# Silu from ScalarE's own function, a stacked mask tile and two-sequence units in a two-layer linear-attention kernel

### What does this kernel compute?

```python
xn = layernorm(x, scale, bias)
q, k, v = xn @ Wq + bq, xn @ Wk + bk, xn @ Wv + bv
# layer 0: k = -inf and v = 0 where mask0 == 1;  layer 1: k += (1 - mask1) * -1e6, v *= mask1
q = softmax(q, over the channels of a head)      # 16 heads in layer 0, 8 in layer 1
k = softmax(k, over the 128 rows)
attn = einsum('bhse,bhsd->bhed', k, v)
y = einsum('bhtd,bhed->bhte', q, attn)
scale, shift = split(silu(cond) @ W_emb + b_emb, 2)         # a scale and a shift for each sequence
h = silu(layernorm(y, g2, b2) * (1 + scale) + shift) @ W_out + b_out
x = x + h
```

### What was edited?

- Silu: `film` is one activation with the function Silu for each sequence, from the bank into `h_t`; `u_t`, `tanh_t` and VectorE's `silu` go. `yn` and `h_t` have four buffers, and in ScalarE's order the `film` of up to three units stand without an exponential between them. The silu of the conditioning stays with tanh.
- Masks: the parts of a mask lie at partitions 0, 32 and 64 of one tile, `mask_stack`; a matmul of 128 columns for each sequence picks its rows with a broadcast column of `pick`. The clearing on ScalarE and the five DMAs from `mparts` go.
- Units: 18, of sizes 2, 2, 4 x 7 in layer 0 and 4 x 7, 2, 2 in layer 1.
- Off GpSimd: `ekn_t` of units 14 to 17 (VectorE scales `attn` by `k_rsum` instead) and `y_norm` of units 16 and 17 (VectorE).
- Setup: the output bias comes by a DMA that repeats it; the weight load is split into q, k, v and out; the folding of layer 0's weights is split into q, k and v; TensorE's warming matmuls (`turn`) go; the film columns of both layers are made together.
- All engines have a new order.

```diff
-UNITS = [(l, f, G) for l in (0, 1) for f in range(0, NSEQ, G)]
+SIZES = ((2, 2) + (4,) * 7, (4,) * 7 + (2, 2))
+UNITS = [(l, sum(SIZES[l][:i]), n) for l in (0, 1) for i, n in enumerate(SIZES[l])]
...
+ELSEWHERE = {"yadj": {"dve": (16, 17)}, "z": {"dve": (16, 17)}}
+KEYS_ON_POOL = 14
+DEEP = 4
...
-        mask_rows = [sb(f"mask_rows{l}", [128, NSEQ * T], BF16) for l in (0, 1)]
+        pick = sb("pick", [128, NSEQ], BF16)
+        mask_stack = [sb(f"mask_stack{l}", [128, T], BF16) for l in (0, 1)]
...
-        yn = two("yn", [128, G, 128])
-        u_t = two("u_t", [128, 512])
-        tanh_t = two("tanh_t", [128, 512])
-        h_t = two("h_t", [128, 512])
+        yn = [sb(f"yn{p}", [128, G, 128]) for p in range(DEEP)]
+        h_t = [sb(f"h_t{p}", [128, 512]) for p in range(DEEP)]
...
-            load_x(0)
-            sp.dma_start(w_raw[:, 0], weights[:, 0]).then_inc(w_in[0], 16)
-            load_x(1)
-            sp.dma_start(cond_sb[:, :], cond).then_inc(cond_in, 16)
-            load_x(2)
-            load_mask_rows(0, 0)
+            load_x(0)
+            load_w(0)
+            load_x(1)
+            load_x(2)
+            sp.dma_start(bias_row[0:1, 1], bias_of(1)).then_inc(brow_in[1], 16)
+            sp.dma_start(cond_sb[:, :], cond).then_inc(cond_in, 16)
+            for p in range(3):
+                sp.dma_start(mask1_f[32 * p:32 * p + 32, :], mask1.rearrange("b t one -> b (t one)")
+                             ).then_inc(mask_in[1], 16)
+            load_x(3)
...
 def y_norm(u):                                   # GpSimd
-                wait(pool, "zt", u - 1)
+                wait(pool, "zt", u + 1 - DEEP)
...
+            def y_norm_dve(u):
+                p, n = u % 2, UNITS[u][2]
+                wait(dve, "yrstd", u + 1)
+                wait(dve, "ystat", u + 1)
+                wait(dve, "zt", u + 1 - DEEP)
+                for i in range(n):
+                    last = nc.vector.tensor_scalar(yn[u % DEEP][:, i, :], y_sb[p][:, one(i)], y_stat[p][:, i, 0:1],
+                                                   y_rstd[p][:, i:i + 1], ALU.subtract, ALU.mult)
+                last.then_inc(S["z_dve"], 1)
...
-            def silu(u):
-                p = u % 2
-                wait(dve, "th", u + 1)
-                wait(dve, "out", u - 1)
-                nc.vector.scalar_tensor_tensor(out=wide(h_t[p], u), in0=wide(tanh_t[p], u), scalar=1.0,
-                                               in1=wide(u_t[p], u), op0=ALU.add, op1=ALU.mult).then_inc(S["h"], 1)
...
 def film(u):                                     # ScalarE
-                wait(act, "h", u - 1)
+                wait(act, "out", u + 1 - DEEP)
                 for i in range(n):
                     col = l * NSEQ + f + i
-                    last = nc.scalar.activation(u_t[u % 2][:, one(i)], b_v[:, one(i)], ACT.Identity,
+                    last = nc.scalar.activation(h_t[u % DEEP][:, one(i)], b_z[:, one(i)], ACT.Silu,
                                                 bias=film_b[:, col:col + 1], scale=film_a[:, col:col + 1])
-                last.then_inc(S["u"], 1)
+                last.then_inc(S["h"], 1)
...
-            def tanh(u):
-                wait(act, "u", u + 1)
-                nc.scalar.activation(wide(tanh_t[u % 2], u), wide(u_t[u % 2], u), ACT.Tanh).then_inc(S["th"], 1)
...
+            x_adjust(0); first_table(); x_adjust(1); x_high(0); high_weights(0, QK); x_adjust(2); cond_tanhs()
+            high_weights(0, VV); q_max_copy(0); x_high(1); k_exp(0); q_exp(0); x_adjust(3); v_copy(0); q_max_copy(1)
+            x_high(2); v_copy(1); q_exp(1); ek_copy(0); k_exp(1); x_adjust(4); q_max_copy(2); x_adjust(5)
+            ek_copy(1); x_high(3); k_exp(2); v_copy(2); q_exp(2); x_high(4); y_adjust(0); q_max_copy(3); ek_copy(2)
+            k_exp(3); x_adjust(6); q_exp(3); film(0); y_adjust(1); ek_copy(3); v_copy(3); q_max_copy(4); x_high(5)
+            film(1); k_exp(4); y_adjust(2); q_exp(4); x_adjust(7); v_copy(4); x_high(6); k_exp(5); ek_copy(4)
+            x_adjust(8); q_max_copy(5); film(2); q_exp(5); y_adjust(3); v_copy(5); x_high(7); k_exp(6); v_copy(6)
+            ek_copy(5); high_weights(1, QKV); q_max_copy(6); y_adjust(4); k_exp(7); q_exp(6); ek_copy(6); x_high(8)
+            film(3); x_adjust(9); x_adjust(10); q_max_copy(7); film(4); q_exp(7); y_adjust(5); v_copy(7); ek_copy(7)
+            k_exp(8); q_max_copy(8); x_high(9); y_adjust(6); film(5); q_exp(8); x_high(10); k_exp(9); v_copy(8)
+            ek_copy(8); x_adjust(11); y_adjust(7); q_max_copy(9); k_exp(10); q_exp(9); film(6); x_adjust(12)
+            q_max_copy(10); ek_copy(9); x_adjust(13); v_copy(9); x_high(11); y_adjust(8); film(7); q_exp(10)
+            v_copy(10); x_high(12); k_exp(11); ek_copy(10); film(8); q_max_copy(11); q_exp(11); y_adjust(9)
+            k_exp(12); v_copy(11); q_max_copy(12); x_adjust(14); ek_copy(11); x_high(13); film(9); x_adjust(15)
+            q_exp(12); ek_copy(12); v_copy(12); y_adjust(10); x_high(14); q_max_copy(13); k_exp(13); q_exp(13)
+            y_adjust(11); film(10); ek_copy(13); x_adjust(16); y_adjust(12); v_copy(13); q_max_copy(14); x_high(15)
+            film(11); k_exp(14); q_exp(14); v_copy(14); y_adjust(13); ek_copy(14); k_exp(15); film(12); x_adjust(17)
+            x_high(16); v_copy(15); ek_copy(15); q_max_copy(15); film(13); q_exp(15); y_adjust(14); k_exp(16)
+            v_copy(16); q_max_copy(16); x_high(17); ek_copy(16); q_exp(16); film(14); q_max_copy(17); y_adjust(15)
+            k_exp(17); v_copy(17); q_exp(17); ek_copy(17); film(15); film(16); film(17)
...
                 ps = wide(b_k, u)
-                mm(ps, mask_pick[:, :], mask_rows[l][:, f * T:(f + n) * T], start=True, stop=False)
-                mm(ps, w_hi[:, l, K], wide(xh_t[p], u), start=False, stop=False)
+                mm(ps, w_hi[:, l, K], wide(xh_t[p], u), start=True, stop=False)
                 mm(ps, w_lo[:, l, K], wide(xh_t[p], u), start=False, stop=False)
+                for i in range(n):
+                    mm(b_k[:, one(i)], pick[:, f + i:f + i + 1].broadcast_to([128, 128]), mask_stack[l][:, :],
+                       start=False, stop=False)
```

More of the change, by code:

```diff
@@ L123, in cond_attention @@
         x_in = [sem(f"x_in{g}") for g in range(FIRST[1])]
[L124 to L129, removed]
+        w_in, wout_in, mask_in, brow_in = (
+            [sem(f"{n}{l}") for l in (0, 1)] for n in ("w_in", "wout_in", "mask_in", "brow_in"))
+        vec_in, emb_in, cond_in, obias_in = (
+            sem(n) for n in ("vec_in", "emb_in", "cond_in", "obias_in"))
+        setup = ("ones ident shapes0 shapes1 pool_link consts pick valid_raw cond_half cols shift cond_tanh "
+                 "cond_silu cond_cols dve_link cols_ps cond_ps film_ps film table")
         R = {n: sem("r_" + n) for n in setup.split()}
-        RL = {n: [sem(f"r_{n}{l}") for l in (0, 1)] for n in "shift fold_ps w_fold w_hi w_lo ob film mask_zero".split()}
+        RL = {n: [sem(f"r_{n}{l}") for l in (0, 1)] for n in "mask fold_ps w_fold w_hi w_lo ob".split()}
         names = ("xsums xstat xadj xrstd xnorm xt xh xl qm qmax qmaxt qmaxT qc eq k kmax kexp krsum ekn ekt ek "
-                 "v vs kv at y qrsum ynorm ysums ystat yadj yrstd z zt u th h out res dout")
+                 "v vs kv at y qrsum ynorm ysums ystat yadj yrstd z zt h out res dout")
         S = {n: sem("s_" + n) for n in names.split()}
+        S.update({f"{n}_{e}": sem(f"s_{n}_{e}") for n in ELSEWHERE for e in ELSEWHERE[n]})
         def wait(eng, name, units):
-            if units > 0:
-                eng.wait_ge(S[name], units)
+            left = max(units, 0)
+            for e, which in ELSEWHERE.get(name, {}).items():
+                there = len([u for u in which if u < units])
+                left -= there
+                if there:
+                    eng.wait_ge(S[f"{name}_{e}"], there)
+            if left:
+                eng.wait_ge(S[name], left)
         def of(u):
@@ L164, in by_seq, with cols_of, fold_of, bias_of @@
             return ap.rearrange("p (b d) -> p b d", d=128)
+        b_z = b_v
+        QK, VV, QKV = slice(0, 2), slice(2, 3), slice(0, 3)
+        def cols_of(parts):
+            return slice(parts.start * 128, parts.stop * 128)
+        def fold_of(l, parts):
+            if parts == VV:
+                return b_kv[:, 0:128]
+            return (y_bank[0] if l == 0 else b_out)[:, cols_of(parts)]
         y_bank = [flat(b_y[:, 0:2, :]), flat(b_y[:, 2:4, :])]
+        def bias_of(l):
+            return vectors[l, 0:3].rearrange("v d -> (v d)").unsqueeze(0)
         block = ctx.enter_context(nc.Block())
@@ L177, in load_x, with load_w, load_w_out, store @@
                 sp.dma_start(slots(u), rows(x, u)).then_inc(x_in[u], 16)
[L179 to L184, removed]
-            load_x(0)
-            sp.dma_start(w_raw[:, 0], weights[:, 0]).then_inc(w_in[0], 16)
-            load_x(1)
-            sp.dma_start(cond_sb[:, :], cond).then_inc(cond_in, 16)
```

(99 more changed lines are left out.)

341 lines of the change are left out of this document (161 added, 180 removed).

### What does the profiler show before the change?

The page is one execution under the profiler, slowest core; times in us unless marked ns, Lnnn a source line. Parts: engine busy times, 40 slices in busy tenths (PEclk is TensorE's granted clock), DMA queues, the critical chain, the costliest instruction groups (busy, mean ns, idle before and its releaser), DMA issues.

```text
span 143.9 us, 3845 instructions
## 1 busy us (share of the span) xinstructions
PE 129.9 (90%) x1085; PEld 104.9 (73%) x1085; DVE 123.4 (86%) x446; ACT 113.0 (78%) x384; POOL 120.8 (84%) x246
## 2 busy tenths in 40 slices
PE   6997699999999999999999799999998999795560
PEld 2335487779788877979788697887887888694450
DVE  3796699999999999999999889999995978968531
ACT  1954779989778987999789699999797989837630
POOL 7397589999999999999999999999999992994500
PEclk9999999999999999999999999999999999999999
DMA  4507910000000000000000000000000220202242
GB/s 146 167 5 247 301 41 2 2 0 0 5 7 2 5 0 0 7 0 0 2 0 5 2 0 7 0 2 0 5 0 0 75 77 0 75 5 73 75 139 79
DMA packets 9319, 5.61 MB, mean 39 GB/s; under 512 B 604, under 2 KB 8912, under 8 KB 9298
## 3 DMA queue, kind: packets, MB, share of 16 engines
q1 hardware_dynamic: 9168, 5.32, 12.4%
q10 hardware_dynamic: 130, 0.05, 0.1%
HBM read 3.23 MB, written 2.10 MB: 37 GB/s over the span
## 4 chain that ended last, share of the span: by engine, by line
POOL 46%; PE 15%; DVE 13%; issue 12%; DMA 6%; ACT 2%; SPq 2%; POOLq 0%; DVEq 0%; ACTq 0%
POOL yn L258 14%; POOL ekn_t L267 11%; POOL xn L242 8%; POOL y_rstd L250 7%; POOL x_rstd L234 6%; DMA xs<-in_x_dram 6%; PE b_out L831 3%; DVE y_sums L479 2%; DVE h_t L448 2%; DVE x_sums L393 1%; DVE y_sb L469 1%; DVE xl_t L417 1%; PE b_y L806 1%; PE b_kv L792 1%; ACT mask_rows L545 1%
## 5 line engine op out<-in xcount | busy, mean ns | idle before, releaser
L258 POOL TENSOR_SCALAR yn<-y_sb,y_adj,y_rstd 128x128 f32<-128x128 f32 x64 | 29.5, 474 | 1.4
L596 ACT ACTIVATE u_t<-b_v,film_b,film_a 128x128 f32<-128x128 f32 x64 | 24.1, 464 | 7.3 <-PE b_v L814 7.2
L242 POOL TENSOR_SCALAR xn<-xs,x_adj,x_rstd 128x128 f32<-128x128 f32 x64 | 28.6, 460 | 1.3
L267 POOL TENSOR_SCALAR ekn_t<-ek_t,k_rsum 128x128 f32<-128x128 f32 x64 | 24.0, 392 | 5.3 <-DVE k_rsum L455 5.2
L605 ACT ACTIVATE ek_t<-b_k,k_nmax 128x128 f32<-128x128 f32 x64 | 22.8, 382 | 0.9 <-DVE k_nmax L434 0.8
L234 POOL TENSOR_TENSOR x_rstd<-x_adj,neg_half 128x4 f32<-128x4 f32 x16 | 17.2, 1076 | 2.9 <-ACT x_adj L553 2.7
L806 PE MATMUL b_y<-attn,eq_t 128*128 128x144 f32 (+1 forms) x128 | 18.4, 287 | 0.0
L250 POOL TENSOR_TENSOR y_rstd<-y_adj,neg_half 128x4 f32<-128x4 f32 x16 | 16.5, 1033 | 2.1 <-ACT y_adj L553 2.1
L831 PEld LDWEIGHTS b_out<-w_raw,h_t 128*128 128x128 f32 x128 | 16.8, 192 | 0.5
L831 PE MATMUL b_out<-w_raw,h_t 128*128 128x128 f32 x128 | 16.9, 275 | 0.0
L806 PEld LDWEIGHTS b_y<-attn,eq_t 128*128 128x128 f32 x128 | 16.5, 190 | 0.4
(11 more groups left out here) (130 smaller groups left out, 360.6 us busy)
## 6 DMA issues: line engine op xcount, KB each, us to landing
xs<-in_x_dram SPq DMA_DIRECT2D x8, 256.0 KB, 5.1
out_dram<-xs SPq DMA_DIRECT2D x8, 256.0 KB, 2.3
w_raw<-in_weights_dram SPq DMA_DIRECT2D x2, 256.0 KB, 3.8
w_emb<-in_emb_w_dram SPq DMA_DIRECT2D x1, 512.0 KB, 3.9
mask_rows<-mparts SPq DMA_DIRECT2D x5, 8.0 KB, 1.8
cond_sb<-in_cond_dram SPq DMA_DIRECT2D x1, 32.0 KB, 3.7
vec_rows<-in_vectors_dram ACTq DMA_DIRECT2D x1, 10.0 KB
bias_row<-in_vectors_dram ACTq DMA_DIRECT2D x1, 4.0 KB
```

The lines of the kernel that those rows point to most:

```text
L242: last = nc.gpsimd.tensor_scalar(xn[p][:, i, :], slots(u)[:, i, :], x_adj[p][:, 0, i:i + 1], x_rstd[p][:, i:i + 1], ALU.add, ALU.mult)
L258: last = nc.gpsimd.tensor_scalar(yn[p][:, i, :], y_sb[p][:, one(i)], y_adj[p][:, 0, i:i + 1], y_rstd[p][:, i:i + 1], ALU.add, ALU.mult)
L267: last = nc.gpsimd.tensor_scalar(ekn_t[p][:, one(i)], ek_t[p][:, one(i)], k_rsum[p][:, i:i + 1], 1.0, ALU.mult, ALU.mult)
L596: last = nc.scalar.activation(u_t[u % 2][:, one(i)], b_v[:, one(i)], ACT.Identity, bias=film_b[:, col:col + 1], scale=film_a[:, col:col + 1])
```

### How long did it take before?

| | |
|---|---|
| median of 3 runs | 146.85 us (145.35 to 146.9) |
| the profiled execution | 145.65 us, span 143.9 us |
| TensorE, matmul / weight load | 129.9 us (90%) / 104.9 us (73%) |
| VectorE | 123.4 us (86%) |
| GpSimd | 120.8 us (84%) |
| ScalarE | 113.0 us (78%) |
| mean granted TensorE clock | 0.999 |

### What did the forecast say?

The prediction took GpSimd to bound the kernel from 40 to 120 us, with ScalarE joining it after the change. It summed 146.85 - 3.5 (start) - 3.8 (end) + 3 (middle) = 142.5 us, range 137 to 150.

### What happened to the run time?

Slower: a run takes 3.5% more time than it did.

| | before | after |
|---|---|---|
| median | 146.85 us (145.35 to 146.9, 4 runs) | 151.61 us (151.08 to 151.94, 4 runs) |
| ratio after / before | | 1.035, 95% interval 1.027 to 1.042 |
| profiled execution | 145.65 us, span 143.9 us | 151.31 us, span 149.4 us |

A forecast was written before the change was run, and what follows sets the result against it.

The forecast's parts named there:

- 21 alternations at 1.28 us: ScalarE: Silu between exponentials in eleven groups, +27 us of table loads; separate tables held nine in ten.
- 126 us of ScalarE busy: ScalarE's whole busy time after the change: 113.0 - 17.6 + 27 + 4 us, the 4 for two more units.
- strongest rival: ScalarE: each alternation costs twice the load's 1.28 us, 153 us busy, about 160 in all; slower by over 1% got 0.18.
- +3 us for the middle: Middle: ScalarE joins GpSimd as the bound, two loads a group hold up k, q and v; +3 us.
- -3.5 us for the start: Start: the clearing (1.81 us) and mask-row stores leave the chain, the first unit's arithmetic halves; -3.5 us.
- the end: From the last yn to the end, 8.65 us: two sequences without tanh_t and h_t need about half; -3.8 us.
- GpSimd to be what binds the kernel before: From 40 to 120 us the kernel before is bound by GpSimd, whose work the chain of waits almost wholly follows.
- -4.7 - 1.8 + 4.2 = -2.3 us: GpSimd's load: 12 sequences' ekn_t leave (-4.7 us), four yn leave (-1.8), four more roots come (+4.2).

The follow-up runs named there:

- the kernel without switches: The changed kernel with the function Tanh in place of Silu in film, one table load instead of 22: 145.01 us, ratio to before 0.992.

### Why was the prediction wrong?

**The main cause.** Silu and Exp need different tables on ScalarE, and the changed order alternates between them 21 times. Each load takes 1.283 us, 26.9 us in all, and makes ScalarE the busiest engine, with 87.2 us of the 90 between 40 and 130 us. With a function of Exp's own table (Tanh) in Silu's place, and nothing else changed, the kernel took 145.0 us in place of 151.6, a ratio to before of 0.992 (0.988 to 0.995) in place of 1.035 (1.027 to 1.042). So 4.3%, about 6.3 us, hang on the loads. All else that the change does, which had to pay for them, brought 0.8%, and that includes the 10.4 us of tanh on ScalarE and the 11.2 us on VectorE that fell away with the old silu.

**The loads were forecast, and their count and price were right.** The prediction had 21 alternations at 1.28 us and 126 us of ScalarE busy; the trace has 22 loads with the first and 125.3 us. The Trainium skill, "ScalarE: Activation LUTs", section "Table sets: the hidden batching unit", says to batch activations by table set; this case shows what is left to pay when that is only half possible. The prediction's strongest rival, a switch at twice the price because ScalarE must run empty, didn't come true: a copy ends at 88.25 us, the load starts at 88.27 and the Silu at 89.56, and ScalarE is idle for 1.4 us in all ahead of the 21 loads. The same page's section "What ACT_TABLE_LOAD costs" adds a drain of about 1.38 us to each load; no such time stands between these instructions here, and the measurement decides.

**The first step that failed: +3 us for the middle.** From the ninth sequence (its exponential of k) to the 49th of 64 the changed kernel took 77.6 us in place of 70.65, +6.9, and from there to the last normalized y +0.4 more. The prediction held the busy sum of ScalarE against that of GpSimd and charged little, as both came out near the same. But each unit passes ScalarE many times (the adjustments of x and y, the copies and exponentials of k, q and v), and what stands behind a load is what the others need next. Without loads the two stretches took 4.1 and 2.4 us less: by one profiled execution of each kernel 6.5 us of the 7.3 are theirs, where +3 had been charged for everything. The waits of the first stretch show it, though in small pieces: VectorE waits 2.0 us for the exponentials of k with the loads and 0.2 without, GpSimd 3.1 us for the adjusted y and 0.8 without.

Without loads the first stretch still took 73.5 us, 2.9 more than before, with ScalarE at 98.9 us busy in all. No single engine holds these: leaving out a third of the k, q and v products shortened that stretch by 0.6 us (and the whole kernel by 3.8), and taking 27 us from GpSimd by 0.5 (the whole by 2.0). That the orders, laid out around the loads, do it is argued, not shown.

**The second, and the larger by size: -3.5 us for the start.** The ninth sequence came 1.8 us later instead of 3.5 earlier, a miss of 5.3 us against the middle's 4.3. The prediction counted the clearing and the mask rows that fell away and not the warming matmuls (products without a use at the start) that fell away with them. The first unit's exponential of k did come 4.2 us earlier (10.57 in place of 14.76 us), but TensorE ran at 1.2 GHz up to 16 us, where it had been at 2.4 GHz by 12. With nine warming matmuls put back it was at 2.4 GHz from 10 us on, and the ninth sequence came 1.4 us earlier, at 25.7 us: level with before, no more. Without the loads it came 0.6 us earlier. What holds the remaining 3 us or so, two rounds of small units in place of one among them, stays open: a kernel with one four-sequence unit in front had this sequence at 25.2 us, but also a clock that rose at 12 us, and ran 155.5 us in all, with orders that probably no longer fit and a clock of 1.2 GHz from 40 to 46 us.

**Right: the end.** -3.8 us had been forecast from the last normalized y to the end of the span, because two sequences are left there in place of four and tanh is gone; it took 5.0 us in place of 8.65, -3.6.

**The sum.** -3.5 + 3 - 3.8 gave -4.3 us; +1.8 + 6.9 + 0.4 - 3.6 is the measured +5.5 us of the span.

**What GpSimd's chain said.** The prediction held GpSimd to be what binds the kernel before, and TensorE, 90% busy, not to. The second was right: with about a third of the k, q and v products left out it ran 0.999 (0.996 to 1.002) of its time. The first wasn't tested, as no run took work from GpSimd in the kernel before. The sum for GpSimd was off: -4.7 - 1.8 + 4.2 = -2.3 us had been forecast, and its busy time fell by 9.0 us, from 120.8 to 111.8. The two more units didn't bring four more roots of 1.04 us, as the roots of a two-sequence unit take 0.70; all roots together rose from 33.7 to 34.0 us. The kernel got slower all the same. In the changed kernel the same cut on TensorE brought the ratio from 1.035 to 1.013, but the profiled execution gained 1.6 us ahead of the ninth sequence and only 0.8 between the ninth and the 49th, so that this doesn't make TensorE the bound of the middle.

**Silu against the old silu inside the new order.** With the old silu (tanh on ScalarE, then VectorE) put back and the rest of the change kept, the kernel took 155.0 us, 3.4 more than with the 22 loads; its steps stood at one guessed place in an order made for Silu, so this doesn't show that Silu is the better choice in an order made for the other. With Silu alone in the old order, two buffers and 27 more loads, it took 168.2 us in place of 146.1, in one run. So the loads cost less in the new order, but the kernel before, with no load in the middle, was better than both.

### What carries over to other kernels?

A new activation function is priced first by its table: count the alternations in the order, multiply by the load (1.28 us here), and hold that against what it saves on the engine that binds, not against the work it removes elsewhere; here 21 loads came against 10.4 us of tanh on the same engine. In a kernel whose engines are all busy for 78% or more, a sum of busy time that just fits still costs: of 26.9 us of loads 6.3 came through, in an order without grouping 22 of 34.6 net. When matmuls without a use go away, look at the spacing of the first real ones: part of a start that was shortened elsewhere can be lost there, 1.4 us here. And before a wait that grew is put down to a cause, look at it in the kernel without that cause: GpSimd's wait for the adjusted y rose from 2.1 to 13.9 us with the change, and 10.6 us of it were there without the loads.

### What did the runs show of the hardware that was not expected?

- In both kernels the granted clock in the rows reads 1.00 for the first 20 us, while the spacing of matmuls shows 1.2 GHz (0.215 us for 256 columns) up to 16 us after the change and 2.4 GHz (0.215 us for 512) from 12 us on before it. The start-to-start spacing is what to read there.
- Two executions of the changed kernel at a mean granted clock of 0.999 and 1.0 spanned 149.1 and 149.4 us, two at 0.988 and 0.989 spanned 150.0 us. No trace shows where the clock fell in those. In the kernel without switches, whose mean was 0.980, it read 0.50 from 138 to 143 us, and the last four products of `b_out` took 1.06 us where the changed kernel's, at 1.00, took 0.61.
- In the kernel with one four-sequence unit in front TensorE was busy for 2.24 of the 5 us from 35 to 40, and the granted clock read 0.50 from 40 to 46 us, though TensorE was busy for 5.96 us of those.
- Silu's activation of 128x128 from PSUM took 456 ns and the Tanh in its place 459 ns, Identity before 464: among these three the function doesn't change the price of the activation; a load ahead of it does.
